# Narrower batch passes, paired transposes and a folded weight product cut in pieces, in a recommender tower

**Trace summary.** The page is one execution under the profiler, slowest core; times in us unless marked ns, Lnnn a source line. Parts: engine busy times, 40 slices in busy tenths (PEclk is TensorE's granted clock), DMA queues, the critical chain, the costliest instruction groups (busy, mean ns, idle before and its releaser), DMA issues.

```text
span 455.9 us, 7585 instructions
## 1 busy us (share of the span) xinstructions
PE 430.7 (94%) x3240; PEld 218.4 (48%) x3240; DVE 288.6 (63%) x248; ACT 83.7 (18%) x167; POOL 242.0 (53%) x260
## 2 busy tenths in 40 slices
PE   3768999999999999999978999999999999999997
PEld 1336666666666666676533333333333333333442
DVE  0025677778768877777667677777888888870000
ACT  1230310300333012103141041000140013002112
POOL 5777777777767757777777777777500000000000
PEclk9857999999999999999999999999999999999999
DMA  8971111111111111111111111111100000000000
GB/s 274 397 271 29 28 28 27 28 27 28 30 22 29 27 22 27 28 28 30 26 29 26 27 26 27 29 28 28 23 1 0 1 0 2 0 1 3 0 1 0
DMA packets 13059, 18.93 MB, mean 42 GB/s; under 512 B 6177, under 2 KB 6849, under 8 KB 13026
## 3 DMA queue, kind: packets, MB, share of 16 engines
q0 software_dynamic: 8192, 8.40, 8.6%
q1 hardware_dynamic: 4834, 10.04, 6.1%
HBM read 18.42 MB, written 0.00 MB: 40 GB/s over the span
## 4 chain that ended last, share of the span: by engine, by line
PE 93%; ACT 2%; DMA 2%; issue 1%; POOL 1%; SPq 1%; ACTq 0%
PE t_ps L318 51%; PE acc L336 25%; PE t_ps L363 9%; PE tp L299 5%; PE t_ps L286 2%; DMA gathered<-tbl_dram,idx 1%; ACT xt L431 1%; ACT mixed L431 1%; DMA b_sb<-b_dram 1%; POOL gathered L275 1%; PE t_ps L391 0%; PE t_ps L290 0%; SPq L243 0%; ACTq L166 0%; ACT kres L431 0%
## 5 line engine op out<-in xcount | busy, mean ns | idle before, releaser
L423 DVE TENSOR_TENSOR prod<-t_ps,xt 128x1024 f32<-128x1024 f32 x232 | 270.3, 1219 | 115.9 <-PE t_ps L318 115.6
L275 POOL DMA_INDIRECT gathered<-tbl_dram,idx x256 | 241.8, 944 | 85.9 <-issue 75.6
L318 PE MATMUL t_ps<-xt,kres 64*128 64x256 f32 (+1 forms) x1488 | 243.9, 467 | 8.1 <-ACT xt L431 8.1
L318 PEld LDWEIGHTS t_ps<-xt,kres 64*128 64x128 f32 x1488 | 138.8, 190 | 97.4 <-issue 43.2
L336 PE MATMUL acc<-prod,sel 128*32 128x256 f32 (+1 forms) x1488 | 119.8, 454 | 0.0
L336 PEld LDWEIGHTS acc<-prod,sel 128*32 128x32 f32 x1488 | 42.0, 109 | 68.8 <-issue 34.6
L431 ACT ACTIVATE xt<-tp 128x256 f32<-128x256 f32 (+1 forms) x48 | 21.8, 455 | 223.7 <-PE tp L299 223.7
L431 ACT ACTIVATE mixed<-xt 64x256 f32<-64x256 f32 (+2 forms) x84 | 44.1, 525 | 1.1
L299 PE MATMUL tp<-ident,gathered 128*128 128x128 f32 x128 | 25.7, 304 | 6.6 <-issue 2.8
L363 PE MATMUL t_ps<-pij,w_eff 128*128 128x512 f32 x64 | 28.0, 596 | 0.0
L299 PEld LDWEIGHTS tp<-ident,gathered 128*128 128x128 f32 x128 | 13.6, 146 | 29.4 <-issue 24.3
(11 more groups left out here) (10 smaller groups left out, 7.5 us busy)
## 6 DMA issues: line engine op xcount, KB each, us to landing
kres<-kres_dram SPq DMA_DIRECT2D x9, 768.0 KB, 13.7
gathered<-tbl_dram,idx POOLq DMA_INDIRECT x256, 2.4
prod<-w_pair_dram SPq DMA_DIRECT2D x1, 512.0 KB, 3.6
prod<-w_dram SPq DMA_DIRECT2D x1, 512.0 KB, 4.5
kres<-kres_dram SPq DMA_DIRECT2D x2, 256.0 KB, 4.3
kres<-kres_dram SPq DMA_DIRECT2D x1, 512.0 KB, 6.1
w_sb<-w_dram SPq DMA_DIRECT2D x1, 512.0 KB, 20.6
idx<-ids_dram SPq DMA_DIRECT2D x1, 128.0 KB, 2.6
```

The lines of the kernel that those rows point to most:

```text
L275: pool.indirect_dma_start(out=gathered[b % GSLOTS][:, t, DIM * half:DIM * (half + 1)], out_offset=None, in_=tables[f], in_offset=bass.Indi ...
L318: mm = pe.matmul(t_ps[:, i % TBUFS, h, s * rows:(s + 1) * rows], kres[64 * h:64 * h + 64, (first + s) * P:(first + s + 1) * P], xt[64 * h: ...
L423: nc.vector.tensor_tensor(to, t, factors(i), ALU.mult).then_inc(prod_ready, 1)
```

**Timings so far.**

| | us |
|---|---|
| time, median of 3 runs (lowest, highest) | 458.59 (457.84, 459.11) |
| time of the profiled execution | 458.07 |
| its span | 455.9 |
| TensorE busy in the span | 430.7 |
| VectorE busy | 288.6 |
| GpSimd busy | 242.0 |
| TensorE busy in 222 to 234 us, where the third pass begins | 9.01 of 12 |
| granted clock, 19 to 40 us | 0.50 to 0.53 |
| granted clock, 7 to 19 us and from 40 us on | 1.00 |

**Computes.**

```python
e = jnp.stack([tbl_0[ids[:, 0]], ..., tbl_31[ids[:, 31]]], axis=1)      # 1024 x 32 x 64
rows, cols = np.triu_indices(32, k=1)
pij = jnp.einsum('bpe,dpe,bpd->bp', e[:, rows], kernel, e[:, cols])     # 1024 x 496
z = pij @ W.T + b                                                       # 1024 x 256
h = jnp.concatenate([z, dense_ctx], axis=1)                             # 1024 x 272
h = jnp.maximum(h @ W_top1 + b_top1, 0.0)                               # 512
h = jnp.maximum(h @ W_top2 + b_top2, 0.0)                               # 256
y = h @ W_top3                                                          # 1
```

**Patch.** The passes become 128, 128, 256, 256 and 256 rows, so a macro of a 128-row pass holds four steps, each matmul with 128 columns. Everything that goes through the PSUM tile `tp` becomes a list of events: the first four blocks singly, then two blocks at a time, and between them the four quarters of the folded weight and the folded bias, which before were done ahead of all else in other banks. An event is placed ahead of the macro that needs it, or, once its gathers should have landed, behind the products of a burst and ahead of the sums (at most two there). The gather buffers are eight of half the size; the inputs of the fold lie in the back half of `pij` and no longer in `prod`. VectorE takes the steps of a macro in one instruction where they follow one another in one block, else two steps at a time.

```diff
-PASS_ROWS = (256, 256, 512)
+PASS_ROWS = (128, 128, 256, 256, 256)
...
-GSLOTS = 4
+GSLOTS = 8
...
+SINGLES = 4
+EVENTS = [("x", (0,)), ("w", 0), ("x", (1,)), ("w", 1), ("x", (2,)), ("x", (3,))]
+for b in range(SINGLES, NB, 2):
+    EVENTS.append(("x", (b, b + 1)))
+    if b in (4, 6):
+        EVENTS.append(("w", b // 2))
+    if b == 8:
+        EVENTS.append(("b", 0))
+EVENT_OF = {b: e for e, (kind, bs) in enumerate(EVENTS) if kind == "x" for b in bs}
+FOLDED = max(e for e, (kind, _) in enumerate(EVENTS) if kind != "x") + 1
...
+def event_places():
+    lead, each = 3.5, 0.93
     lands, at = [], lead
     for b in range(NB):
         at += 2 * tiles_in(b) * each
         lands.append(at)
...
+    for n, burst in enumerate(BURSTS):
+        for i in burst:
+            while e < len(EVENTS) and e <= EVENT_OF[needs(i)]:
+                before.setdefault(i, []).append(e)
+                now = max(now, due(e)) + 0.6
+                e += 1
+            now += 0.63
+        placed = 0
+        while e < len(EVENTS) and due(e) <= now and placed < 2:
+            behind.setdefault(n, []).append(e)
+            now += 0.4
+            e += 1
+            placed += 1
+        now += 0.31 * len(burst) + 0.2
...
-        gathered = [sb(f"gathered{i}", [P, 4, P]) for i in range(GSLOTS)]
+        gathered = [sb(f"gathered{i}", [P, 2, P]) for i in range(GSLOTS)]
...
-        wp_sb = prod[:, PRODS - 2, :, :]
-        w1_sb = prod[:, PRODS - 1, :, :]
+        wp_sb = pij[:, 0:2, HALF:]
+        w1_sb = pij[:, 2:4, HALF:]
...
         @block.tensor
...
+            def event(e):
+                kind, what = EVENTS[e]
+                if e:
+                    pe.wait_ge(tp_stored, e)
+                if kind == "x":
+                    for n, b in enumerate(what):
+                        pe.wait_ge(block_in[b % GSLOTS], landed(b))
+                        for t in range(tiles_in(b)):
+                            at = (n * tiles_in(b) + t) * P
+                            mm = pe.transpose(tp[:, at:at + P], gathered[b % GSLOTS][:, t, :], ident[:])
+                elif kind == "w":
+                    if what == 0:
+                        pe.wait_ge(w_in, 64)
                     for c in range(2):
+                        mm = pe.matmul(tp[:], wp_sb[:, c, P * what:P * (what + 1)], w1_sb[:, c, :],
                                        start=(c == 0), stop=(c == 1))
+                else:
+                    for m in range(H1 // P):
+                        for c in range(2):
+                            mm = pe.matmul(tp[:, m:m + 1], w1_sb[:, c, P * m:P * (m + 1)], bp_sb[:, c:c + 1],
+                                           start=(c == 0), stop=(c == 1))
+                mm.then_inc(tp_filled, 1)
...
-            pe.wait_ge(w_in, 64)
-            fold_weights()
             pe.wait_ge(ident_loaded, 16)
-            pe.wait_ge(w_eff_done, 1)
             for n, burst in enumerate(BURSTS):
                 for i in burst:
-                    for b in BLOCKS_AT.get(i, ()):
-                        transpose_block(b)
+                    for e in EVENTS_BEFORE.get(i, ()):
+                        event(e)
                     products(i)
+                for e in EVENTS_BEHIND.get(n, ()):
+                    event(e)
...
         @block.vector
...
-                nc.vector.tensor_tensor(to, t, factors(i), ALU.mult).then_inc(prod_ready, 1)
+                to, t = (x.rearrange("p h (s n) -> p h s n", s=k)
+                         for x in (prod[:, i % PRODS, :, :], t_ps[:, i % TBUFS, :, :]))
+                row = [STEPS[first + s][:3] for s in range(k)]
+                whole = all(r == ("R", row[0][1] + s, row[0][2]) for s, r in enumerate(row))
+                at = k if whole else 2
+                for s in range(0, k, at):
+                    last = nc.vector.tensor_tensor(to[:, :, s:s + at, :], t[:, :, s:s + at, :], factors(i, s, at),
+                                                   ALU.mult)
+                last.then_inc(prod_ready, 1)
...
         @block.scalar
...
+            def store(e):
+                kind, what = EVENTS[e]
+                act.wait_ge(tp_filled, e + 1)
+                if kind == "x":
+                    p, n, k = what[0] // BLOCKS, what[0] % BLOCKS, len(what)
+                    last = copy(xt[:, n:n + k, PASS_AT[p]:PASS_AT[p] + PASS_ROWS[p]],
+                                tp[:, 0:k * PASS_ROWS[p]].rearrange("p (k n) -> p k n", k=k))
+                elif kind == "w":
+                    last = copy(w_eff[:, what, :], tp[:])
...
+                last.then_inc(tp_stored, 1)
```

More of the change, by code:

```diff
@@ L122, in needs @@
     return p * BLOCKS + max(STEPS[s + j][2] for j in range(k))
-def block_places():
-    lead, each = 4.0, 0.93
+SINGLES = 4
[10 more added lines that the diff above has]
+    lead, each = 3.5, 0.93
     lands, at = [], lead
@@ L131, in block_places, with due @@
         lands.append(at)
[L132 to L144, removed]
+    before, behind, e, now = {}, {}, 0, 0.0
+    def due(e):
+        return lands[EVENTS[e][1][-1]] if EVENTS[e][0] == "x" else 0
+    for n, burst in enumerate(BURSTS):
[12 more added lines that the diff above has]
+        now += 0.31 * len(burst) + 0.2
+    assert e == len(EVENTS)
+    return before, behind
+EVENTS_BEFORE, EVENTS_BEHIND = event_places()
+PLACE = {e: i for i, es in EVENTS_BEFORE.items() for e in es}
+PLACE |= {e: BURSTS[n][-1] + 1 for n, es in EVENTS_BEHIND.items() for e in es}
 MIX_USES = []
@@ L154 @@
 for n, (p, w, first, _) in enumerate(MIX_USES):
-    at = max(first - 6, PLACE[p * BLOCKS + 4 * w + 3], MIX_USES[n - 1][3] + 1 if n else 0)
-    assert at <= first and at not in MIX_AT
-    MIX_AT[at] = n
+    at = max(first - 6, PLACE[EVENT_OF[p * BLOCKS + 4 * w + 3]], MIX_USES[n - 1][3] + 1 if n else 0)
+    assert at <= first
+    MIX_AT.setdefault(at, []).append(n)
 K_CHUNKS = [(0, 4), (4, 8), (8, 16)] + [(s, min(s + 12, NSTEPS)) for s in range(16, NSTEPS, 12)]
@@ L202, in build @@
         banks = [t_ps[:, (NM + i // 2) % TBUFS, i % 2, :] for i in range(2 * TBUFS)]
-        fold_banks = [t_ps[:, i // 2, i % 2, :] for i in range(5)]
         idx_in = sem("idx_in")
@@ L210, in build @@
         block_in = [sem(f"block_in{i}") for i in range(GSLOTS)]
-        transposed = sem("transposed")
-        x_ready = sem("x_ready")
+        tp_filled = sem("tp_filled")
+        tp_stored = sem("tp_stored")
         mixed_ready = sem("mixed_ready")
@@ L217, in build @@
         pij_ready = sem("pij_ready")
-        w_eff_mm = sem("w_eff_mm")
-        w_eff_done = sem("w_eff_done")
         w_eff_in = sem("w_eff_in")
@@ L250, in _ @@
                 sp.dma_start(dst, src).then_inc(tower_in, 16)
-            sp.wait_ge(w_eff_done, 1)
+            sp.wait_ge(tp_stored, FOLDED)
             for g in range(4):
@@ L270, in _ @@
                 if b >= GSLOTS:
-                    pool.wait_ge(transposed, b - GSLOTS + 1)
+                    pool.wait_ge(tp_filled, EVENT_OF[b - GSLOTS] + 1)
                 for t in range(tiles_in(b)):
@@ L282, in _ @@
         def _(pe):
-            def fold_weights():
-                for m in range(QUARTERS):
-                    for c in range(2):
[L286 to L290, removed]
-                                       start=(c == 0), stop=(c == 1))
[L292 to L300, removed]
+            def event(e):
[11 more added lines that the diff above has]
+                        pe.wait_ge(w_in, 64)
+                    for c in range(2):
+                        mm = pe.matmul(tp[:], wp_sb[:, c, P * what:P * (what + 1)], w1_sb[:, c, :],
+                                       start=(c == 0), stop=(c == 1))
+                else:
[4 more added lines that the diff above has]
+                mm.then_inc(tp_filled, 1)
             seen = {"k": -1, "x": -1}
@@ L311, in products @@
                     seen["x"] = needs(i)
-                    pe.wait_ge(x_ready, needs(i) + 1)
+                    pe.wait_ge(tp_stored, EVENT_OF[needs(i)] + 1)
                 if i >= TBUFS:
@@ L371, in _ @@
             pe.wait_ge(w_eff_in, 16 * 4)
-            pe.wait_ge(dense_in[0], 16 * 4)
-            pe.wait_ge(dense_in[1], 16 * 4)
+            for p in range(NPASS - 2):
+                pe.wait_ge(dense_in[p], 16 * 4)
             pe.wait_ge(prod_ready, NM - 2)
@@ L379, in _ @@
                 first_layer(0, m)
-            pe.wait_ge(dense_in[NPASS - 1], 16 * 4)
+            for p in range(NPASS - 2, NPASS):
+                pe.wait_ge(dense_in[p], 16 * 4)
             for m in range(4):
@@ L396, in _, with factors @@
         def _(dve):
-            def factors(i):
-                p, first, k = MACROS[i]
-                kind, m, _, _, _ = STEPS[first]
+            def factors(i, s, k):
+                p, first, _ = MACROS[i]
+                kind, m, _, _, _ = STEPS[first + s]
                 rows = slice(PASS_AT[p], PASS_AT[p] + PASS_ROWS[p])
-                if kind == "R" and k == 1:
```

(35 more changed lines are left out.)

**Effect.** The edit saved 1.2% of the run time.

The changed kernel takes 452.85 us (median of 4 runs, 451.58 to 453.88), against 458.41 us for the kernel before on the same chip: ratio 0.9877, 95% interval [0.9848, 0.9906]. That is 5.6 us, where 10 were forecast. The profiled execution took 451.58 us with a span of 449.7 us.

What follows compares the result with a forecast made beforehand. TensorE was taken to set the time, except at the start, where it waits for gathered blocks. From 458.6 us, 17 less (20 and 3 less, 6 back) and 7 more for width gave about 448 us, between 434 and 468.

Steps and rivals of the forecast that it cites:

- hunger for gathers through eight blocks: At the start, TensorE waits for gathered blocks for about the first eight blocks; first sums come only at 44.8 us.
- 16 gathers less: At the start, 128-row blocks need 16 gathers and not 32, at 1.24 us each: 20 us less.
- 6 were given back for the fold: At the start, the fold shares a shorter hungry stretch, part of it at the low clock: 6 us more.
- the terms for it came to 14: Terms for the start: 20 us less for gathers, with 6 us given back for the fold.
- 3 us for the third pass: The third pass, which began with about 3 us of idle TensorE, begins with smaller blocks: 3 us less.
- The price of the width: Cost of 128-column matmuls in products, sums and VectorE's work: 2, 3 and 2 us, together 7 us more.
- where 2 were given: Products: a pair's weight loads take 117 ns, just above its 114 ns; about 2 us more over 62 macros.
- The sums: Sums have 29 ns a record, and eight of their loads took 0.16 us: a small loss, 3 us.
- VectorE's busy time: VectorE's 1.22 us a macro grows where a macro is split, close to TensorE's 1.38 us: 2 us more.
- The rival by which a pair pays 190 ns for its loads: Narrow products can't hide their weight loads: 38 us more, about 484 us; slower was given 0.25.
- the terms for it came to a loss of 4: Terms after the first sums: 7 us more for the width against 3 us less for the third pass.

**Why the kernel got faster, and why the forecast was half right.**

**The main cause is the event list, the way the transposes are fed to TensorE, and not the narrow passes.** With the narrow passes alone the kernel took 468.5 us, 2.2% more than before. With the same passes and the event list it took 452.9 us, 1.2% less than before: the list took off 15.7 us. Whether the fold of W into `W_top1` stood ahead of all else made no difference to that: with the list and the fold first it took 452.5 us. With the event list and four passes of 256 rows the kernel took 454.1 us, 0.9% less than before; that lies so close to 452.9, with overlapping intervals, that no run shows a gain of the narrow passes beside the events.

**How the list gives time.** TensorE holds 92% of the chain that ends last, and what it pays for a block depends on where the block stands. A block of two tiles inside the products of a burst (four macros) cost 0.57 us; two such blocks at once, between products and sums, cost 0.59 us together. From the first sums to the end the narrow passes take 424.3 us with single blocks ahead of the macros (and the fold ahead of all), 418.6 us with single blocks in the places of the event list, and 408.2 us with the change: going from single blocks to pairs is worth 10.4 us there, and the rest of the list 5.7 us. Pairs ahead of a macro weren't tried, nor pairs in the passes of before, so pairing and place are told apart only in that order. The events with four passes of 256 rows take 402.3 us there against 411.2 before, but 4.1 of these 8.9 us are waits of TensorE, 5.5 us down to 1.4; before, 5.1 us of them stood at the start of the 512-row pass, which that run doesn't have. How much of the 8.9 us is the list isn't shown.

**The narrow passes at the start.** The forecast took the start for hunger for gathers through eight blocks: 16 gathers less, 20 us, of which 6 were given back for the fold. That step failed. A gather brings 128 rows of one field, so a tile of two fields takes two. TensorE's waits for a gather ended with the fifth block of two tiles, after 20 gathers; with narrow blocks of one tile they end after 12. That is 8 gathers of 1.25 us, and the wait did end 10.3 us sooner, at 23.0 and not 33.3 us. What lay behind that wait was TensorE's own time: in the kernel before 5.4 us of products at half speed, after the change the rest of the fold. The fold's price was about right: leaving it out takes 6.0 us off the changed kernel and 0.3 us (ratio 0.999, interval up to 1.0) off the one before. So the start gave 3.2 us where the terms for it came to 14. Folding first doesn't get the 6 us back: 452.5 us. TensorE, busy 1.37 of the 3 us from 22 to 25 us, then begins the products at 26.2 us, and 112 records take 2.08 + 3.78 + 5.89 = 11.75 us, against about 6.6 at full speed, with the granted clock at 0.50 from 25 to 35 us, the 1.2 GHz level. The Trainium skill ("TensorE: Matmul & The Clock Gate", section "What's actually happening") names the same two states, 1.2 GHz for idle and 2.4 GHz for busy; the trace agrees, with 16 records in 2.08 us at one and 1.16 us at the other.

**The later pass.** The forecast gave 3 us for the third pass, which began with 3 us of idle TensorE and was to begin with smaller blocks. Most of that idle time was a wait for ScalarE: seven copies into `mixed` (the factors of VectorE's products for some steps), 4.89 us, ran ahead of the store that released the products at 232.73 us. ScalarE's timeline, then TensorE's, of the kernel before:

```profile
226.89 4.89 ACT L431 ACTIVATE mixed<-xt 64x512 f32<-64x512 f32 x7
231.81 0.38 ACT L431 ACTIVATE pij<-acc 128x256 f32<-128x256 f32 x1
232.09 0.59 ACT L431 ACTIVATE xt<-tp 128x512 f32<-128x512 f32 x1
...
232.73 3.70 PE L318 MATMUL t_ps<-xt,kres 64*128 64x512 f32 x16 [2.31 <-ACT xt L431]
```

In the changed kernel this happens at the third pass again, the first of 256 rows (the same two timelines):

```profile
127.43 3.19 ACT L459 ACTIVATE mixed<-xt 64x256 f32<-64x256 f32 x7 [4.38 <-DVE prod L449]
...
130.64 0.60 ACT L459 ACTIVATE xt<-tp 128x512 f32<-128x512 f32 x1
...
131.29 2.00 PE L345 MATMUL t_ps<-xt,kres 64*128 64x256 f32 x16 [1.31 <-ACT xt L459]
```

TensorE's idle time between the first sums and the tower was 5.5 us before, 5.1 of it at the start of the 512-row pass, and is 4.8 us now, 3.4 of it at the start of the first 256-row pass: 0.7 us gained, not 3. Both are passes wider than the one ahead of them; with four passes of 256 rows no wait stands at the start of a later pass. Whether the width is the reason isn't shown: with every block single at the widths of the change, no wait there is longer than 0.5 us.

**The price of the width.** This was forecast as 7 us and measured as about 2. The products cost 3.77 us a burst and not 3.65, so 0.12 x 15.5 = 1.9 us for 62 macros, where 2 were given: a pair of records takes 3.77 / 32 = 118 ns, close to the 117 ns that the forecast took from a row of weight loads. The sums lost 0.02 us a burst, 0.3 us and not 3 in all. VectorE's busy time didn't move (288.6 to 288.7 us), where 2 us had been put; after the first sums it stands on the chain with 1.4 us, ahead of the copies into `mixed` at 127.43 us. The rival by which a pair pays 190 ns for its loads is refuted. The Trainium skill (same page, "Back-to-back issue gap") gives about 81 ns for a matmul of 128 columns in a stream of loads and matmuls. By that an estimate is 64 x 81 ns = 5.2 us a burst; the trace has 3.77 us, with two halves of the array at work, and the trace decides.

**What the forecast left out.** Narrower passes mean more blocks, 80 and not 48, and each single block interrupts TensorE. The narrow passes alone lose 13.1 us after the first sums, about 2 of it the width. There the transposes keep TensorE busy for 28.6 us and not 21.4, and the products for 241.8 and not 231.6 (records overlap a little, so these add up to more than the loss). The pairing exists to pay for that. The forecast had no term for these 13 us (but the width), nor for the 16 us that the event list takes off the same stretch. They nearly cancel: the stretch gave 3.0 us where the terms for it came to a loss of 4, and the start gave 11 us less than its terms. That the time came out near the forecast, 5.6 us faster where 10 were forecast, is therefore luck in good part.

**What to carry to other kernels.**

Count how often a stream of matmuls is interrupted, not only the interrupting work: here the kernel took 14 us less with the same 128 transposes in pairs of blocks than block by block. When a first wait is shortened, list what lies behind it on the same engine and at which clock it will run, since work that was free in the wait (the fold) is paid for as soon as the wait is gone. Change a width and the order of work in separate runs: here the width alone lost 10 us, the order on top of it gained 16, and the sum hid both.

**What the runs showed of the hardware.**

- Float32 products of 128 columns on half the rows run at nearly full rate beside their weight loads: 118 ns a pair of records, against 114 ns by halving the 256-column pair.
- Float32 products on half the rows are cut at a cost: a burst of 256 columns takes 3.65 us in one piece and 1.93 + 1.93 us in two with a block's transposes between.
- The recorded clock doesn't always tell the speed. In the changed kernel without the fold the granted clock reads 1.00 in every window of the start, yet the first 16 records, from 19.13 us on, took 2.08 us, as long as 16 records took elsewhere at a granted 0.50. The kernel before without the fold shows the same: 8 records of 256 columns in 2.08 us, from 24.60 us on, at a granted 1.00. What else slowed them stays open.
